# A graph network's second edge loop: basis products over eight groups, selection matrices four pairs ahead

### What does this kernel compute?

```python
W = (w_comp @ weight.reshape(B, I * O)).reshape(R, I, O)   # 4 bases, 8 relations
proj = jnp.einsum('ni,rio->nro', h, W)
msg = proj[src, rel_type]
agg = jax.ops.segment_sum(msg, dst, num_segments=h.shape[0])
out = h @ root_weight + agg + bias
return jax.nn.relu(out)
```

### Which lines change?

The basis products are formed once for eight groups (four pairs, an "oct"): ScalarE writes its copies side by side into `A`, and four products of 512 columns replace four sets of four products of 128. S has four buffers in place of two, half of them in a new tile, and is made up to four pairs ahead; `hot` now waits for its own earlier reader on VectorE. The additions into `aggT` lag eleven pairs instead of three. The relation types and the places in the window, loaded whole before, are loaded for each eight groups into two buffers.

```diff
@@ -17,6 +17,8 @@
 PPL = GPL // 2
 QUAD = 2
 BANKS = 4
+OCT = 4
+BEHIND = 11
 
 
 def after(eng, sem, n):
@@ -1014,6 +1016,7 @@
 
         l1_consts = sem("l1_consts")
         l1_iota = sem("l1_iota")
+        kinds_loaded = [sem(f"kinds_loaded{n}") for n in range(2)]
         l1_idx_ready = sem("l1_idx_ready")
         l1_gathered = [sem(f"l1_gathered{n}") for n in range(PPL)]
         types_hot = sem("types_hot")
@@ -1023,7 +1026,7 @@
         pair_done = sem("pair_done")
         sums_copied = sem("sums_copied")
         l1_added = sem("l1_added")
-        sum_sems = [l1_consts, l1_iota, l1_idx_ready, *l1_gathered, types_hot, coef_step, hot_ready, sel_ready, pair_done,
+        sum_sems = [l1_consts, l1_iota, *kinds_loaded, l1_idx_ready, *l1_gathered, types_hot, coef_step, hot_ready, sel_ready, pair_done,
                     sums_copied, l1_added]
 
         def sum_edges(tag):
@@ -1032,22 +1035,25 @@
 
                 L1I = NGRP // GPL
                 GN, SN = GPL * GT * D, 2 * 2 * GT * NB * W
+                NOCT = NPAIR // OCT
                 assert NGRP % GPL == 0 and L1I >= 3 and GN + SN <= NT * P
                 G = hT[:, 0:GN].rearrange("p (s j d) -> p s j d", s=GPL, j=GT)
-                S = hT[:, GN:GN + SN].rearrange("p (c t b w) -> p c t b w", c=2, t=2 * GT, b=NB)
-
-                def rounds(eng, step):
-
-                    for q in range(PPL):
-                        step(0, q)
-                    with eng.Fori(1, L1I - 1) as i:
+                S = [hT[:, GN:GN + SN].rearrange("p (c t b w) -> p c t b w", c=2, t=2 * GT, b=NB),
+                     sb("S", [P, 2, 2 * GT, NB, W], fp32)]
+
+                def rounds(eng, step, lead=1):
+
+                    for i in range(lead):
+                        for q in range(PPL):
+                            step(i, q)
+                    with eng.Fori(lead, L1I - 1) as i:
                         for q in range(PPL):
                             step(i, q)
                     for q in range(PPL):
                         step(L1I - 1, q)
 
-                typ = sb("typ", [P, ET], i32)
-                relc = sb("relc1", [P, ET], bf16)
+                typ = sb("typ", [P, 2, TPI], i32)
+                relc = sb("relc1", [P, 2, TPI], bf16)
                 V = sb("V", [P, NB, D], fp32)
                 compb = sb("compb", [P, NB, NR], fp32)
                 rel_no = sb("rel_no", [P, NR], fp32)
@@ -1055,10 +1061,10 @@
                 tprod = sb("tprod", [P, TPI, NB, NR], fp32)
                 coef = sb("coef", [P, TPI, NB], fp32)
                 hot = sb("hot", [P, 2, 2 * GT, W], fp32)
-                A = sb("A", [P, 2, 2, NB, W], fp32)
+                A = sb("A", [P, 2, NB, OCT, 2 * W], fp32)
                 idxs = sb("idxs1", [P, GPL, GT], i32)
                 psA = ps("psA1", [P, BANKS, 2 * NB * W])
-                psV = ps("psV1", [P, BANKS, 512])
+                psV = ps("psV1", [P, 2, OCT * 2 * W])
 
                 with nc.Block() as block:
                     @block.sync
@@ -1066,8 +1072,16 @@
                         sp.dma_start(V[:, :, :], basis.rearrange("b i o -> i b o")).then_inc(l1_consts, 16)
                         for b in range(NB):
                             sp.dma_start(compb[:, b, :], comp_t[b, :].partition_broadcast(P)).then_inc(l1_consts, 16)
-                        sp.dma_start(relc[:, :], relc_tab).then_inc(l1_consts, 16)
-                        sp.dma_start(typ[:, :], type_cols).then_inc(l1_consts, 16)
+
+                        def step(i, q):
+                            if q % OCT == 0:
+                                c, n = q // OCT, 2 * i + q // OCT
+                                if there(n - 2):
+                                    sp.wait_ge(hot_ready, OCT * (n - 2) + OCT)
+                                    sp.nop(nofuse=True)
+                                sp.dma_start(typ[:, c, :], type_cols[:, bass.ds(n * TPI, TPI)]).then_inc(kinds_loaded[c], 16)
+                                sp.dma_start(relc[:, c, :], relc_tab[:, bass.ds(n * TPI, TPI)]).then_inc(kinds_loaded[c], 16)
+                        rounds(sp, step)
 
                     @block.gpsimd
                     def _(pool):
@@ -1091,53 +1105,53 @@
 
                     @block.tensor
                     def _(pe):
-                        pe.wait_ge(l1_consts, 16 * (NB + 3))
+                        pe.wait_ge(l1_consts, 16 * (NB + 1))
 
                         def sums(i, q):
 
                             p, b = PPL * i + q, q % BANKS
                             if there(p - BANKS):
                                 pe.wait_ge(sums_copied, p - BANKS + 1)
+                            pe.wait_ge(sel_ready, p + 1)
                             pe.wait_ge(l1_gathered[q], 16 * 2 * GT * (i + 1))
                             for u in range(2):
-                                pe.wait_ge(sel_ready, 2 * p + u + 1)
                                 for j in range(GT):
                                     ins = nc.tensor.matmul(psA[:, b, u * NB * W:(u + 1) * NB * W], G[:, 2 * q + u, j, :],
-                                                           S[:, q % 2, u * GT + j, :, :].rearrange("p b w -> p (b w)"),
+                                                           S[q // 2 % 2][:, q % 2, u * GT + j, :, :].rearrange("p b w -> p (b w)"),
                                                            start=u + j == 0, stop=u * GT + j == 2 * GT - 1)
                             return ins
 
-                        def bases(p, b):
-                            pe.wait_ge(sums_copied, p + 1)
-                            if there(p - BANKS):
-                                pe.wait_ge(l1_added, 2 * (p - BANKS) + 2)
+                        def bases(c):
+
                             for n in range(NB):
-                                ins = nc.tensor.matmul(psV[:, b, 0:2 * W].rearrange("p (u w) -> p u w", u=2), V[:, n, :],
-                                                       A[:, b % 2, :, n, :], start=n == 0, stop=n == NB - 1)
+                                ins = nc.tensor.matmul(psV[:, c, :], V[:, n, :], A[:, c, n, :, :].rearrange("p o w -> p (o w)"),
+                                                       start=n == 0, stop=n == NB - 1)
                             return ins
 
                         def step(i, q):
                             p = PPL * i + q
                             ins = sums(i, q)
-                            if there(p - 2):
-                                ins = bases(p - 2, (q + BANKS - 2) % BANKS)
+                            if q % OCT == OCT - 1 and there(p - 2 * OCT + 1):
+                                ins = bases((q // OCT + 1) % 2)
                             ins.then_inc(pair_done, 1)
                         rounds(pe, step)
-                        bases(NPAIR - 2, BANKS - 2).then_inc(pair_done, 1)
-                        bases(NPAIR - 1, BANKS - 1).then_inc(pair_done, 1)
+                        pe.wait_ge(sums_copied, NPAIR)
+                        pe.wait_ge(l1_added, 2 * OCT * (NOCT - 2))
+                        bases((NOCT - 1) % 2).then_inc(pair_done, 1)
 
                     @block.scalar
                     def _(act):
                         def step(i, q):
                             p = PPL * i + q
                             act.wait_ge(pair_done, p + 1)
-                            nc.scalar.activation(A[:, q % 2, :, :, :].rearrange("p u b w -> p (u b w)"), psA[:, q % BANKS, :],
+                            nc.scalar.activation(A[:, q // OCT, :, q % OCT, :].rearrange("p b (u w) -> p b u w", u=2),
+                                                 psA[:, q % BANKS, :].rearrange("p (u b w) -> p b u w", u=2, b=NB),
                                                  ACT.Copy).then_inc(sums_copied, 1)
                         rounds(act, step)
 
                     @block.vector
                     def _(dve):
-                        dve.wait_ge(l1_consts, 16 * (NB + 3))
+                        dve.wait_ge(l1_consts, 16 * (NB + 1))
                         dve.wait_ge(l1_iota, 1)
 
                         def indices(i, q):
@@ -1149,10 +1163,11 @@
                             nc.vector.tensor_copy(idxs[:, 2 * q:2 * (q + QUAD), :].rearrange("p s j -> p (s j)"),
                                                   idx0[:, bass.ds(p * 2 * GT, QUAD * 2 * GT)]).then_inc(l1_idx_ready, 1)
 
-                        def coefs(n):
-
-                            dve.nop(nofuse=True)
-                            nc.vector.tensor_tensor(thot[:, :, :], typ[:, bass.ds(n * TPI, TPI)].unsqueeze(2).to_broadcast([P, TPI, NR]),
+                        def coefs(i, c):
+
+                            n = 2 * i + c
+                            dve.wait_ge(kinds_loaded[c], 32 * (i + 1))
+                            nc.vector.tensor_tensor(thot[:, :, :], typ[:, c, :].unsqueeze(2).to_broadcast([P, TPI, NR]),
```

(58 more changed lines are left out.)

### What did one profiled run look like?

The page is one execution under the profiler, slowest core; times in us unless marked ns, Lnnn a source line. Parts: engine busy times, 40 slices in busy tenths (PEclk is TensorE's granted clock), DMA queues, the critical chain, the costliest instruction groups (busy, mean ns, idle before and its releaser), DMA issues. The chain is left out here.

```text
span 8444.3 us, 110496 instructions
## 1 busy us (share of the span) xinstructions
PE 5803.6 (69%) x26138; PEld 4313.2 (51%) x26138; DVE 4151.4 (49%) x7816; ACT 920.8 (11%) x1415; POOL 6198.9 (73%) x6283
## 2 busy tenths in 40 slices
PE   6878788778877888888755555555555555555555
PEld 5555555555555555555544444444444444444444
DVE  5555555555555555555634444444434434444443
ACT  3111111111111111111310000000000000000001
POOL 3777777777777777777367777777777777777775
PEclk8998989999899889888978888888888888888888
DMA  6333333333333333433422111111111111111113
GB/s 175 98 98 98 97 99 97 97 98 98 98 97 98 97 98 98 98 97 99 94 62 51 49 49 50 50 50 50 50 49 50 49 49 50 50 50 50 49 50 69
DMA packets 424868, 644.62 MB, mean 76 GB/s; under 512 B 128466, under 2 KB 244890, under 8 KB 424196
## 3 DMA queue, kind: packets, MB, share of 16 engines
q0 software_dynamic: 200704, 411.44, 20.1%
q1 hardware_dynamic: 211348, 226.21, 9.6%
q10 hardware_dynamic: 12768, 6.42, 0.3%
HBM read 615.44 MB, written 28.13 MB: 76 GB/s over the span
## 5 line engine op out<-in xcount | busy, mean ns | idle before, releaser
L1087 POOL DMA_INDIRECT hT<-h_tab,idxs x3136 | 3179.5, 1014 | 970.1 <-issue 952.6
L547 POOL DMA_INDIRECT G<-p_tab,idxs x3136 | 3018.1, 962 | 994.7 <-issue 946.2
L1105 PE MATMUL psA<-hT 128*128 128x256 f32 x6272 | 2077.3, 503 | 1741.6 <-DMA hT<-h_tab,idxs 1445.9
L1105 PEld LDWEIGHTS psA<-hT 128*128 128x128 f32 x6272 | 1598.0, 261 | 2139.0 <-issue 1199.3
L671 DVE TENSOR_TENSOR_SCAN R<-mk,R,psM 128x512 f32<-128x512 bf16 x784 | 1003.4, 1280 | 1537.6 <-PE psM L585 947.5
L1190 DVE TENSOR_TENSOR aggT<-psV,aggT 128x64 f32 x784 | 176.2, 225 | 2394.8 <-PE psV L1115 1726.0
L574 PE MATMUL psZ<-ident,G 128*128 128x128 f32 x3136 | 515.5, 289 | 777.4 <-DMA G<-p_tab,idxs 776.9
L585 PE MATMUL psM<-Z,w 128*128 128x512 f32 x1568 | 958.9, 698 | 0.0
L1177 DVE TENSOR_TENSOR hT<-hot,coef 128x1024 f32<-128x1024 f32 x784 | 926.7, 1223 | 21.7
L579 PE MATMUL psZ<-oh,Qw 65*128 65x512 f32 x1568 | 907.2, 663 | 11.6 <-DVE oh L661 11.6
L642 ACT ACTIVATE Z<-psZ,b1c 128x512 f32<-128x512 f32 x784 | 538.6, 687 | 3427.0 <-PE psZ L579 3423.5
(11 more groups left out here) (84 smaller groups left out, 2228.1 us busy)
## 6 DMA issues: line engine op xcount, KB each, us to landing
mk<-marks SPq DMA_DIRECT2D x392, 256.0 KB
G<-p_tab,idxs POOLq DMA_INDIRECT x3136
pl<-marks SPq DMA_DIRECT2D x392, 128.0 KB
hT<-h_tab,idxs POOLq DMA_INDIRECT x3136, 2.5
Qw<-q_tab SPq DMA_DIRECT2D x784, 32.0 KB
xa<-in_x SPq DMA_DIRECT2D x14, 448.0 KB, 5.3
p_tab<-pr SPq DMA_DIRECT2D x14, 448.0 KB, 3.3
oh<-in_w SPq DMA_DIRECT2D x392, 4.0 KB
```

The costliest lines, as they stand in the source:

```text
L547: pool.indirect_dma_start(G[:, s, j, :], None, p_tab, bass.IndirectOffsetOnAxis(ap=idxs[:, s, j:j + 1], axis=0)).then_inc(gathered[s], 16)
L1087: pool.indirect_dma_start(G[:, s, j, :], None, h2_tab, bass.IndirectOffsetOnAxis(ap=idxs[:, s, j:j + 1], axis=0)).then_inc(l1_gathered[q], 16)
L1105: ins = nc.tensor.matmul(psA[:, b, u * NB * W:(u + 1) * NB * W], G[:, 2 * q + u, j, :], S[:, q % 2, u * GT + j, :, :].rearrange("p b w -> ...
```

### How fast was the old version?

| what | before |
|---|---|
| median of 3 runs (lowest to highest) | 8444.28 us (8442.89 to 8457.99) |
| the profiled execution's own time, and its span | 8446.31 us, 8444.3 us |
| busy over the span: GpSimd, TensorE, VectorE, ScalarE | 73%, 69%, 49%, 11% |
| first and last gather of the second edge loop (L1087) begin at | 4257.5 and 8391.4 us |
| busy of the sums (L1105), bases (L1115), S products (L1177) | 2077.3, 413.0, 926.7 us |

### Did it help?

Change in run time: +0.61%.

| what | before | after |
|---|---|---|
| median (lowest to highest), 8 runs each | 8443.33 us (8439.25 to 8457.99) | 8495.10 us (8492.2 to 8503.91) |
| ratio to before, 95% interval | | 1.0061 (1.005 to 1.0072) |
| span of the profiled execution | 8444.3 us | 8500.6 us |
| gathers of the second edge loop, busy | 3179.5 us | 3224.3 us |

The change cost 0.6%, 51.8 us by the medians. The spans of the two profiled executions differ by 56.3 us, and four stretches between marks on GpSimd account for that: the phase ahead of the loop ended 3.2 us later (`rel_no` at 4242.61 before, 4245.85 after; not touched by the change), from there to the first gather took 6.6 us less (14.86 to 8.27), from the first to the last gather's start 44.8 us more (4133.9 to 4178.7), and from there to the end 14.8 us more (52.91 to 67.75).

What follows compares the result with a forecast made beforehand. The prediction took GpSimd's gathers to bound the second edge loop. From 8444 us, +30 in the loop, -6 at the start and +10 at the end gave 8478 us; it forecast 8475 us, range 8370 to 8560.

Steps and rivals of the forecast that it cites:

- The bound: Second edge loop: GpSimd's 3136 gathers set the pace, so wider basis products and earlier selection matrices bring about 0 us.
- The mechanism: Second edge loop: a gather beginning inside VectorE's `hot` ends later by what was left of it; about 215 us lengthening.
- The size in the loop: Second edge loop: lengthening of gathers rises from 0.55 to 0.63 us per pair, +30 us, very uncertain.
- the burst's placing: Second edge loop: first product begins just before a gather's start, costing nearly its whole 1.2 us; 0.63 us per pair averaged.
- What was said to lock the bursts: Second edge loop: VectorE waits every second pair for a gather's landing, then does two pairs locked to the 1.25 us cycle.
- The loads: Loop start: loads of types and rows no longer hold up VectorE's first copy; 6 us saved of 11 us.
- The end: Loop end: 16 additions instead of 6 follow the last sums, 1.03 us each, +10 us.

### Why was the prediction right, and where its steps were off?

The forecast was 8475 us, a slowdown; measured were 8495 us, and 8443 before. The main cause of the measured outcome: GpSimd's gathers set the pace of the loop, a gather that begins while VectorE works on two inputs from SBUF ends later by the rest of that operation, and the change moved VectorE's bursts to places in the gathers' cycle where that costs more. The gathers' busy time grew by 44.8 us (3179.5 to 3224.3) of a span that grew by 56.3; the rest is the longer end, 14.8 us, less 6.6 us at the loop's start, and 3.2 us ahead of the loop that have nothing to do with it.

- *The bound.* That the loop is paced by the gathers, and that wider basis products and selection matrices made earlier therefore save nothing by themselves, held: GpSimd's idle time was 970 us before and 963 us after, nearly all the fixed 0.30 us between gathers.
- *The mechanism.* That the lengthening comes from VectorE's operations was read from two pairs of rows; it is shown now, and the condition that was not in the forecast with it: two inputs in SBUF. Reductions with one input and additions from PSUM lengthened no gather. With `hot`, the result of the comparison and an input of the products, placed in PSUM, so that the products read one input from SBUF, the changed kernel took 8263 us, its gathers were busy 2987 us, and none of the 700 gathers that fell in a product was lengthened. With the same done to the kernel before (and its `psV` cut to two banks to make room) it took 8328 us, more than the changed one, so the loss is not some other cost of the change in the loop. What a gather loses is a little less than the forecast had it: what is left of the operation about 0.1 us after the gather's start, not at its start. The gather that the forecast read had 0.36 us of `hot` left when it began and took 0.24 longer.
- *The size in the loop.* Forecast were +30 us, measured +44.8, on a lengthening of 218 us by the trace (the forecast's 0.07 us for each of 3136 gathers is 220, not its 215). The step that was mis-sized is the burst's placing. The prediction let a gather hit the first product nearly whole in the first pair of each burst of two; this was so in the third pair of each oct (four pairs) alone (0.88 us lost on average, 86.6 us over 98 octs), not in the first, where the coefficients come ahead and all lengthening came to 0.38 us. And it left out the second wait: in the fourth pair VectorE stands between comparison and products until TensorE's basis products are done (410 us of waiting in all, 96 times), which parts one burst in two; a gather is hit in nearly each part, 84 us over the octs against 50.5 before. The average of the four pairs, 0.66 us, came near the forecast's 0.63 by luck, since the four parts did not fall as it said. Luck, too, has a share in the sign: putting the third pair's burst half a microsecond later, by an extra operation, gave 8446 us, where the changed kernel without its later loads took 8497 beside it, and brought the lengthening to 208 us, under that of the kernel before.
- *What was said to lock the bursts.* The prediction put it to VectorE running ahead until it waits for a landing. The waits are there (191 times, 1724 us), and comparisons after an addition start in the same tenth of a microsecond of the cycle 184 times of 191, where before no tenth held more than 33 of 195. But with VectorE held to two pairs ahead again, without those waits, the kernel still took 8498 us: the bursts fell elsewhere at the same price. So this step failed as a statement of cause: the waits set the places in the changed kernel, but the loss does not need them. Which part of the change moved the bursts was not isolated. The basis products in one step of four and the additions eleven pairs behind both remained in that run; neither was tried alone, and this stays open.
- *The loads.* Small loads of types and rows were given no price but the earlier start. With all but the first ones left out the kernel took 8497 us, against 8495 with them, so that was right; the start came out 6.6 us shorter, forecast 6.
- *The end.* Forecast +10 us, measured +14.8. The additions at the end were counted, 16 instead of 6, but the later half of them came 1.1 us apart rather than 1.0: 16.7 us in all against 5.3 before, +11.3. And the first of them came 3.3 us later after the last gather, behind wide basis products of 3.6 us, which were not in the sum.

### What carries over to other kernels?

Where GpSimd's gathers set the pace, look at the spread of their durations before anything else: a floor of 0.94 us under a mean of 1.03 was 260 us here, and moving one input of VectorE's longest operation into PSUM made the kernel 234 us faster, while fewer and wider products on TensorE brought nothing. In the kernel before the same move brought 129 us: of the 234, some 146 are the collisions of the products themselves, and the rest came because the comparisons happened to fall at cheaper places. While such collisions remain, what a change of the other engines' timing does to the loop is in good part luck: the four placings of nearly the same work seen here cost 208, 218, 257 and 260 us. The Trainium skill, page "SBUF — State Buffer", section "Who interferes with whom", names the pair of operations to look for, two SBUF inputs on VectorE beside a GpSimd instruction that reads SBUF, and the runs here agree.

### What did the runs show of the hardware?

A gather was lengthened only if an operation with two inputs in SBUF was running about 0.1 us after the gather's start, and then by what was left of that operation (median difference 0.03 us). A gather that came just as one product followed the other was let through: one in the kernel before, begun 0.06 us ahead of a second product, took 0.95 us. A gather also ran unharmed beside an operation that began later: in the changed kernel 338 gathers had no such operation 0.13 us after their start and met one before their end, and none was lengthened. A reduction of 448 elements on VectorE, 0.61 us, put into the loop 98 times, made the kernel 51.5 us faster.
